# Two attention layers with mixture-of-experts: work moved between VectorE, ScalarE and GpSimd, and maxima split in two parts

**Trace summary.** The page is one execution under the profiler, slowest core; times in us unless marked ns, Lnnn a source line. Parts: engine busy times, 40 slices in busy tenths (PEclk is TensorE's granted clock), DMA queues, the critical chain, the costliest instruction groups (busy, mean ns, idle before and its releaser), DMA issues. The chain is left out here.

```text
span 1848.4 us, 44757 instructions
## 1 busy us (share of the span) xinstructions
PE 1509.7 (82%) x14491; PEld 1253.5 (68%) x14492; DVE 1165.4 (63%) x3254; ACT 707.4 (38%) x1516; POOL 724.4 (39%) x616
## 2 busy tenths in 40 slices
PE   3799988999982777844888888888752999999997
PEld 2677877788761566633566666666432999999996
DVE  4678876878762334334778888887752455555543
ACT  2344534444430111102354544554421444444443
POOL 4234333344233655553123333333235344446422
PEclk9899999999996999975799999999985999999998
DMA  2433333232214666651323332332225233333322
GB/s 89 106 83 102 95 86 97 81 105 79 80 36 137 115 120 112 115 104 54 99 78 109 92 111 81 110 83 82 71 69 177 59 69 91 91 89 85 87 46 40
DMA packets 211174, 167.03 MB, mean 90 GB/s; under 512 B 23042, under 2 KB 203620, under 8 KB 210788
## 3 DMA queue, kind: packets, MB, share of 16 engines
q1 hardware_dynamic: 179556, 124.56, 24.4%
q0 software_dynamic: 28416, 40.03, 11.7%
q10 hardware_dynamic: 3072, 0.79, 0.2%
HBM read 63.40 MB, written 50.51 MB: 62 GB/s over the span
## 5 line engine op out<-in xcount | busy, mean ns | idle before, releaser
L839 DVE TENSOR_REDUCE a_row_max<-a_scores 128x2 f32<-128x512 f32 x256 | 172.3, 683 | 53.3 <-PE a_scores L1455 49.7
L1693 POOL DMA_INDIRECT out_rows<-e_y,e_token x68 | 110.5, 1625 | 239.2 <-DVE e_y L1749 219.3
L1163 ACT ACTIVATE a_probs<-a_scores_t 128x384 f32<-128x384 f32 (+1 forms) x256 | 132.2, 546 | 163.6 <-PE a_scores_t L1470 82.1
L1163 ACT ACTIVATE a_w_rows<-a_scores_t 128x384 f32<-128x384 f32 (+1 forms) x256 | 138.7, 543 | 142.6 <-PE a_scores_t L1473 74.2
L1775 ACT ACTIVATE e_h<-e_h,t_up_bias 128x256 f32<-128x256 f32 x272 | 110.3, 444 | 206.2 <-PE e_h L1811 206.2
L685 POOL DMA_INDIRECT routed_rows_dram<-r_rows,r_slot x128 | 125.6, 981 | 96.4 <-issue 96.4
L1826 PE MATMUL e_y_bank<-e_down_hi,e_hidden_hi 128*128 128x256 f32 x544 | 157.9, 290 | 0.4 <-DVE e_hidden_lo L1722 0.3
L1811 PE MATMUL e_h<-e_xs_hi,e_up_hi 128*128 128x256 f32 x544 | 155.4, 286 | 1.8 <-DVE e_xs_lo L1714 1.6
L1811 PE MATMUL e_h<-e_xs_lo,e_up_hi 128*128 128x256 f32 x544 | 154.7, 284 | 0.0
L1811 PE MATMUL e_h<-e_xs_hi,e_up_lo 128*128 128x256 f32 x544 | 154.6, 284 | 0.0
L1826 PE MATMUL e_y_bank<-e_down_lo,e_hidden_hi 128*128 128x256 f32 x544 | 153.8, 283 | 0.0
(11 more groups left out here) (267 smaller groups left out, 4673.5 us busy)
## 6 DMA issues: line engine op xcount, KB each, us to landing
a_q_stack<-a_parts SPq DMA_DIRECT2D x384, 64.0 KB, 2.7
a_k_stack<-a_parts SPq DMA_DIRECT2D x384, 64.0 KB, 2.6
e_xs_rows<-routed_rows_dram SPq DMA_DIRECT2D x76, 258.0 KB, 3.2
a_ctx_rows<-in_ctx SPq DMA_DIRECT2D x32, 256.0 KB, 3.1
t_up<-in_L_ffn_W SPq DMA_DIRECT2D x8, 1024.0 KB, 5.0
t_down<-in_L_ffn_W SPq DMA_DIRECT2D x8, 1024.0 KB, 7.6
x_rows<-in_x SPq DMA_DIRECT2D x16, 256.0 KB, 3.1
x_mid_dram<-x_rows SPq DMA_DIRECT2D x16, 256.0 KB, 2.9
```

The costliest lines, as they stand in the source:

```text
L839: nc.vector.reduce_max(row_max[:, :, h], bank[:].rearrange("p (c t) -> p c t", c=TC), AX_X).then_inc(maxed, 1)
L1163: nc.scalar.activation(probs[h % NP][:, 0:width], scores_t[h % 2][:, 0:width], ACT.Exp).then_inc(probs_ready, 1)
L1693: pool.indirect_dma_start(out=x_acc, out_offset=bass.IndirectOffsetOnAxis(ap=token[p][:, c:c + 1], axis=0), in_=y[p][:, c, :], in_offset=N ...
```

**Timings so far.**

| | before |
|---|---|
| median of 3 runs | 1853.02 us (1850.38 to 1857.22) |
| profiled execution | 1850.12 us, its span 1848.4 us |
| first layer's attention, 150 to 450 us | PE busy 278.07, DVE 239.57, ACT 136.68, POOL 123.91 us; PEclk 0.98 |
| second layer's attention, 900 to 1350 us | PE busy 388.15, DVE 371.28, ACT 225.01, POOL 144.69 us; PEclk 0.99 |
| its steps | about 31 us in the first layer, 30.6 us in the second |
| wait of TensorE for the split maxima (L1321), first stretch | 7.4 us in 10 waits |
| mask row on DVE (L787), second layer | 416 ns each |

**Computes.**

```python
# x, ctx: (16, 256, 256); 16 heads of 16; 8 experts, top 2; valid_len is 69 for every batch
def _L0_xattn_ref(q, k, v, Wq, Wk, Wv, bv, Wo, bo):
    qh = (q @ Wq.T).reshape(Bq, Sq, N_HEADS, hd).transpose(0, 2, 1, 3)
    kh = (k @ Wk.T).reshape(Bq, Sq, N_HEADS, hd).transpose(0, 2, 1, 3)
    vh = (v @ Wv.T + bv).reshape(Bq, Sq, N_HEADS, hd).transpose(0, 2, 1, 3)
    scores = jnp.einsum('bhsd,bhtd->bhst', qh, kh) * scale
    mask = jnp.triu(jnp.ones((Sq, Sq), dtype=bool), k=0).at[0, 0].set(False)
    probs = jax.nn.softmax(jnp.where(mask, -jnp.inf, scores), axis=-1)
    out = jnp.einsum('bhst,bhtd->bhsd', probs, vh)
    return out.transpose(0, 2, 1, 3).reshape(Bq, Sq, HIDDEN_F) @ Wo.T + bo

def _L1_xattn_ref(query, key, value, valid_len, W_q, W_k, W_v, W_o):
    q, k, v = split_heads(query, W_q), split_heads(key, W_k), split_heads(value, W_v)
    scores = jnp.einsum('bqhd,bkhd->bhqk', q, k) / np.sqrt(hd)
    kmask = jnp.arange(S)[None, None, None, :] < valid_len[:, None, None, None]
    attn = jax.nn.softmax(jnp.where(kmask, scores, NEG), axis=-1)
    return jnp.einsum('bhqk,bkhd->bqhd', attn, v).reshape(B, S, D) @ W_o.T

x = x + jnp.tanh(g_xattn[0]) * _L0_xattn_ref(_layernorm(x), ctx, ctx, ...)
x = x + jnp.tanh(g_ffn[0]) * _L0_ffn_ref(_layernorm(x), ...)    # softmax gate, top 2 of 8 experts, a shared expert
x = x + jnp.tanh(g_xattn[1]) * _L1_xattn_ref(_layernorm(x), ctx, ctx, valid_len, ...)
x = x + jnp.tanh(g_ffn[1]) * _L1_ffn_ref(_layernorm(x), ...)    # normalised projection as gate, top 2 of 8 experts
```

**Patch.** In the first layer, ScalarE instead of VectorE copies k and v out of PSUM; the bias of v is no longer added to v but is multiplied by the output weights and added to the output bias, once, at the start. In both layers the maxima are split in two bf16 parts instead of three, with two VectorE operations instead of four, and go to the stack with one DMA instead of three; the split of the second half comes ahead of the shared expert's addition. In the second layer GpSimd instead of VectorE makes the two masks, a step earlier and for all 128 partitions, and the gate's slots come one head later (`GATE_AT` 2 instead of 1). `mark_chosen` shares a slot with `index_to_float`, which is a head earlier in the first layer. In both layers ScalarE copies the routing rows at head 10 of the next step instead of head 13, and evicts the turned routing rows at head 13 instead of 14. The constants `O_AT`, `V_AT`, `RANK_AT` and `CTX_AT` are 4, 6, 9 and 12, as before, and `MP` is 2.

```diff
                             sp.dma_start(k_stack[p][at:at + HD, hs, :], parts[p][:, KC + half, k, :]).then_inc(stacked[half][p], 16)
...
                         if not causal:
+                            need(sp, mask_done, i.at(2) + 1)
                             row = mask_row[p][STACK:STACK + 2, :].unsqueeze(1).to_broadcast((2, HH, S))
...
                 if i.has(-2 if soft else -1):
...
                 if isinstance(b, int) and b == 0:
...
                 nc.gpsimd.tensor_tensor(x_rows(b), x_rows(b), sh_down_bias[:].unsqueeze(1).to_broadcast((P, TC, D)), ALU.add).then_inc(sh_x_biased, 1)
+            def take_len(b):
+                nc.gpsimd.tensor_copy(len_now[:], lens_f[:, bass.ds(b, 1)]).then_inc(len_taken, 1)
+                pool.wait_ge(len_taken, b + 1)
+            def mark_valid():
+                nc.gpsimd.tensor_scalar(valid[:], iota_t[:], len_now[:, 0:1], None, ALU.is_lt).then_inc(valid_done, 1)
+            def mark_mask(p):
+                nc.gpsimd.tensor_scalar(mask_row[p][:], iota_t[:], len_now[:, 0:1], neg_col[:, 0:1], ALU.is_ge, ALU.mult).then_inc(mask_done, 1)
             def send_rows(i):
...
                     nc.gpsimd.tensor_tensor(rest[:], qk[:], parts[p][:, :, 0, :], ALU.subtract).then_inc(part_rest, 1)
+                if not causal and i.has(3):
+                    take_len(i.at(3))
                 if not soft and i.has(-2):
                     invert_norm(i)
+                if not causal and i.has(3):
+                    mark_valid()
+                    need(pool, stacked[1][i.par(3)], i.half(3) * 16 * STACK_DMAS)
                 if i.has(2):
...
                     nc.gpsimd.tensor_tensor(parts[p][:, :, 2, :], rest[:], parts[p][:, :, 1, :], ALU.subtract).then_inc(parts_ready, 1)
+                if not causal and i.has(3):
+                    mark_mask(i.par(3))
                 if i.has(-1):
...
                     if soft:
...
             dve.wait_ge(consts_ready, N_READY)
...
             if causal:
-                nc.vector.tensor_scalar(bo_rows[:], bo_rows[:], keep.tanh_gates[:, gate_col:gate_col + 1], None, ALU.mult).then_inc(bo_gated, 1)
+                for m in range(KC):
+                    src = ctx_rows[1][:, 0, m * P:(m + 1) * P].rearrange("p (half n d) -> p half n d", half=2, d=HD)
+                    for half in range(2):
+                        last = nc.vector.tensor_copy(bv_rows[:, m, :, half, :], src[:, half])
+                last.then_inc(bv_spread, 1)
             else:
...
             ln_apply(0, 0)
+            if causal:
+                dve.wait_ge(bv_mixed, 1)
+                nc.vector.tensor_tensor(bo_rows[:], bo_rows[:], stage[1][:, D:2 * D], ALU.add).then_inc(bo_summed, 1)
+                dve.wait_ge(bo_summed, 1)
+                nc.vector.tensor_scalar(bo_rows[:], bo_rows[:], keep.tanh_gates[:, gate_col:gate_col + 1], None, ALU.mult).then_inc(bo_gated, 1)
             dve.wait_ge(r_consts_ready, 1)
             dve.wait_ge(r_loaded, 16 * N_LOADS)
...
             def evac_k(i):
...
                 need(dve, part_rest, b)
-                if causal:
-                    dve.wait_ge(k_done, b + 1)
-                    nc.vector.tensor_copy(qk[:, KC:2 * KC, :].rearrange("p c s -> p (c s)"), stage[0][:]).then_inc(k_ready, 1)
-                else:
-                    n = bass.ds(b, 1)
-                    nc.vector.tensor_scalar(valid[:], iota_t[:], lens_f[:, n], None, ALU.is_lt).then_inc(valid_done, 1)
-                    if i.has(0):
-
-                        dve.wait_ge(stacked[1][p], i.half(2) * 16 * STACK_DMAS)
-                    nc.vector.tensor_scalar(mask_row[p][STACK:STACK + 2, :], iota_t[STACK:STACK + 2, :], lens_f[STACK:STACK + 2, n],
-                                            neg_col[STACK:STACK + 2, :], ALU.is_ge, ALU.mult).then_inc(valid_done, 1)
-                    dve.wait_ge(valid_done, 2 * b + 2)
-                    dve.wait_ge(k_done, b + 1)
-                    nc.vector.tensor_tensor(qk[:, KC:2 * KC, :], stage[0][:].rearrange("p (c s) -> p c s", c=KC),
-                                            valid[:].unsqueeze(1).to_broadcast((P, KC, S)), ALU.mult).then_inc(k_ready, 1)
+                dve.wait_ge(valid_done, b + 1)
+                dve.wait_ge(k_done, b + 1)
+                nc.vector.tensor_tensor(qk[:, KC:2 * KC, :], stage[0][:].rearrange("p (c s) -> p c s", c=KC),
+                                        valid[:].unsqueeze(1).to_broadcast((P, KC, S)), ALU.mult).then_inc(k_ready, 1)
             def invert_dens(i, d, m, part):
                 b = i.at(d)
...
                 b, p = i.at(1), i.par(1)
...
                 need(dve, pv_done, (b - 1) * GROUPS)
-                out = v_pad[p][:, PAD:].rearrange("p (n w) -> p n w", w=VW)[:, :, 0:HD]
-                src = stage[1][:].rearrange("p (n w) -> p n w", w=HD)
-                if causal:
-                    nc.vector.tensor_tensor(out, src, bv_rows[:].rearrange("p c (h w) -> p (c h) w", w=HD), ALU.add).then_inc(v_ready, 1)
-                else:
-                    nc.vector.tensor_copy(out, src).then_inc(v_ready, 1)
+                nc.vector.tensor_copy(v_pad[p][:, PAD:].rearrange("p (n w) -> p n w", w=VW)[:, :, 0:HD],
+                                      stage[1][:].rearrange("p (n w) -> p n w", w=HD)).then_inc(v_ready, 1)
             def turned_lo(i, out, bank, hi_done, ready):
...
                 dve.wait_ge(max_hi, n)
-                nc.vector.scalar_tensor_tensor(out=max_rest[:, :, hs], in0=row_max[:, :, hs], scalar=-1.0, in1=max_parts[:, :, half, 0, :],
-                                               op0=ALU.mult, op1=ALU.subtract).then_inc(max_r1, 1)
-                dve.wait_ge(max_r1, n)
-                nc.vector.tensor_copy(max_parts[:, :, half, 1, :], max_rest[:, :, hs]).then_inc(max_mid, 1)
-                dve.wait_ge(max_mid, n)
-                nc.vector.tensor_tensor(max_parts[:, :, half, 2, :], max_rest[:, :, hs], max_parts[:, :, half, 1, :],
-                                        ALU.subtract).then_inc(max_ready, 1)
+                nc.vector.scalar_tensor_tensor(out=max_parts[:, :, half, 1, :], in0=row_max[:, :, hs], scalar=-1.0,
+                                               in1=max_parts[:, :, half, 0, :], op0=ALU.mult, op1=ALU.subtract).then_inc(max_ready, 1)
             def route_stats(i):
                 b = i.at(-1)
...
                     invert_dens(i, -1, 1, 0)
...
                     divide(i, -1, 1)
-                if i.has(2):
+                if not causal and i.has(2):
                     evac_k(i)
...
                         row_maxima(i, h)
-                    if h == 2 and not soft and i.has(-2):
+                    if h == GATE_AT + 1 and not soft and i.has(-2):
                         floor_ss(i)
-                    if h == 3 and i.has(-2):
+                    if h == GATE_AT + 2 and i.has(-2):
                         if not soft:
...
                         pick_top(i)
-                    if h == 4 and i.has(-2):
+                    if h == GATE_AT + 3 and i.has(-2):
                         pick_index(i)
-                    if h == 5 and i.has(-2):
+                    if h == GATE_AT + 4 and i.has(-2):
                         index_to_float(i)
...
-                    if h == 6 and i.has(-2):
+                    if h == GATE_AT + 4 and i.has(-2):
                         mark_chosen(i)
...
-                    if h == 7 and i.has(1):
+                    if not causal and h == V_AT + 1 and i.has(1):
                         evac_v(i)
...
                         turned_lo(i, xn_t, stage[0], xn_hi_done, xn_t_ready)
...
                     if h == 10 and i.has(-2):
...
                         ln_stats(i.at(4), i.half(4), i.par(4))
...
                     if h == 12 and i.has(4):
...
                         divide(i, 0, 0)
+                if i.has(1):
+                    split_max(i, 1)
                 if soft and i.has(-2):
                     add_shared(i)
-                if i.has(1):
-                    split_max(i, 1)
             pipeline(dve, step, B, FIRST, LAST, HEAD, TAIL)
...
                 need(act, part_rest, b)
                 nc.scalar.activation(qk[:, 0:KC, :].rearrange("p c s -> p (c s)"), stage[0][:], ACT.Copy, scale=scale).then_inc(q_ready, 1)
+            def evac_k(i):
+                b = i.at(2)
+                act.wait_ge(k_done, b + 1)
+                nc.scalar.activation(qk[:, KC:2 * KC, :].rearrange("p c s -> p (c s)"), stage[0][:], ACT.Copy).then_inc(k_ready, 1)
+            def evac_v(i):
+                b, p = i.at(1), i.par(1)
+                act.wait_ge(v_done, b + 1)
+                need(act, pv_done, (b - 1) * GROUPS)
+                nc.scalar.activation(v_pad[p][:, PAD:].rearrange("p (n w) -> p n w", w=VW)[:, :, 0:HD],
+                                     stage[1][:].rearrange("p (n w) -> p n w", w=HD), ACT.Copy).then_inc(v_ready, 1)
             def cut_hi(i):
...
                 act.wait_ge(q_ready, b + 1)
...
```

(101 more changed lines are left out.)

8 lines of the change are left out of this document (5 added, 3 removed).

**Effect.** Change in run time: -2.6%.

| | before | changed |
|---|---|---|
| median | 1854.43 us (1850.38 to 1857.22, 4 runs) | 1806.8 us (1800.76 to 1809.59, 4 runs) |
| ratio to before | 1 | 0.974 [0.9708, 0.9773] |
| ratio on another chip, 5 runs | 1 (1849.27 us) | 0.974 [0.9716, 0.9764] (1801.31 us) |
| span of the profiled execution | 1848.4 us | 1807.8 us |

What follows compares the result with a forecast made beforehand. TensorE sets the pace in both attention layers, so only its short waits, plus what shortens at the ends, can be won. 28 + 19 - 3 = 44 us, rounded down to 41: 1812 us, range 1792 to 1840.

Steps and rivals of the forecast that it cites:

- The second layer's term: Second attention layer: shorter TensorE waits for the routing-row copy and k eviction; 1.9 us a step kept, 15 steps, 28 us.
- the first layer's: First attention layer: VectorE sheds evictions and two operations per maxima split, shortening the maxima wait; 1.2 us, 16 steps, 19 us.
- two waits of 2.3 us a step: Second layer, TensorE: wait for ScalarE's routing-row copy (1.2 us a step) and for VectorE's k eviction (1.1) both go.
- The forecast's last step down, from 44 to 41 us: Whole kernel: the summed gain of 44 us rounded down to 41 for waits that turn up elsewhere.
- The rival: Both layers: in-order ScalarE blocks and delays exponentials, Pool's masks delay k; about 1865 us; slower by over 0.5%: 0.05.

**Why the forecast came out right, and where its terms were off.**

The forecast was 1812 us and the kernel took 1806.8; the direction, the range and the total of 41 us (47.6 measured) held. The second layer's term was right in its waits and too large; the first layer's was right in size by luck.

**The main cause.** The kernel is faster because TensorE waits less at the seams, where one step of the pipeline turns into the next, and the largest single part of that is the split of the row maxima in two parts instead of three. Put back to three parts with three DMAs it took 1828 us (ratio 0.9877 instead of 0.974), 25 us more, over half of the whole gain. About 20 of them belong to the two VectorE operations left out at each split: with three parts and one DMA it took 1822 us (0.9849), with VectorE 20 us busier and the matmuls and copies of the maxima as long as before. At the second of the two splits in a step, these operations stand at the end of VectorE's list, ahead of the turned maxima for which TensorE waits before it can project k; without them steps are 0.5 us shorter in the first layer and 0.6 us in the second. The forecast counted these operations only in the first layer, and within a term that it gave mostly to evictions. How much a part is worth depends on what else has changed: one DMA instead of three, put alone into the kernel before, won 20 us, and taken out of the changed kernel beside three parts it cost only about 5.

**Second layer, 28 us forecast.** Measured from its first to its last q eviction (ScalarE's copy of the projected q, one a step): 22.3 us, 1.4 us a regular step where 1.9 were forecast. That TensorE's wait for the turned routing rows (17.2 us) would go was right. ScalarE's DMA issue was one half of it and the slots the other: the kernel before with one DMA instead of three has 9.6 us of that wait left and is 1.1% faster; the changed kernel with only the old slots has 9.6 us of it too and is 0.3% slower. That the wait for k's eviction (16.1 us) would go was right as well. Either of its two cures is enough: with the masks back on VectorE and the gate at the second head the wait is gone too, and with the gate undone and the masks on GpSimd 1.7 us of it are left. The masks back on VectorE still cost 12 us (1813 us); what grew there was the wait for row maxima (31.4 us against 23.9). The forecast took 0.42 us for each mask; one took that (416 ns), the other 345 ns. The gate's move to the second head, to which the forecast also gave that wait, was worth nothing: undone, the kernel took 1797.5 us (0.971, interval overlapping that of 0.974), and the drain of the pipeline is 5 us shorter. TensorE's wait for row maxima grew from 13.9 to 24.6 us, but it is 12.4 us with the gate undone, at steps of the same length, so its growth doesn't explain the 0.5 us a step that the forecast had too much. That term was sized by what was kept of two waits of 2.3 us a step; which part of them other waits took up stays open.

**First layer, 19 us forecast, 21.5 measured, for other reasons.** The forecast let the evictions that VectorE sheds (0.69 and 0.68 us) shorten the wait for maxima. With them back on VectorE the kernel took 1804.8 us (0.9741): they are worth nothing, since VectorE then waits 12.0 us less for TensorE's scores in 300 us, for 11.4 us more work. The failed step was to read a wait of 13.9 us as spread over all steps. 7.8 us of it were two waits in two steps of 35.6 and 37.1 us, where the others took 30.1. Those two steps gave 13.9 of the 21.5 us. The rest is 0.7 us a step, 0.5 of it from the maxima. That the sum came near is luck.

**The two long steps** came, by all that was tried, of where VectorE's loop ended in its program. At the jump back it stood still for 3.25 us with nothing to wait for, TensorE then idled 3.81 us and came back with a granted clock of 0.73 over 5 us. Memsets that bring the changed kernel's loop to the same end (instruction 632) bring both steps back, at 33.7 to 33.9 us, 4.3 to 4.5 us each over the regular ones; 15 memsets that leave it ending at 606 do not. In the kernel before the two steps were 5.5 and 7.0 us over its regular ones, so 9 of these 12.5 us are shown to come of the loop's end and the rest is not explained. The change made VectorE's program shorter, and this came with it, in no term of the forecast. That the instructions are fetched anew there is an inference: packets of one instruction queue appear in that stretch only in the kernels that have the gap (8 or 7 of them in 100 us), and the profile doesn't say which engine they are for. The Trainium skill ("Trainium Architecture — The Big Picture", The software stack) has the instruction streams moved to each engine's memory when the program is loaded; these traces show instruction packets moving during the run (42 on that queue between 100 and 1700 us in the changed kernel).

**The rest.** The start was 2.2 us longer, 3 forecast, for mixing the bias into the output bias. The forecast's last step down, from 44 to 41 us, had no row behind it. The rival, that ScalarE in order would hold up exponentials, did not show: TensorE's wait for them in the second layer fell from 7.2 to 3.0 us.

**What stays open.** Of the 20.7 us between the profiled spans with three parts (one DMA) and with two, 10.0 lie between the first and last q eviction of the first layer, 6.6 in the second's and 4.1 elsewhere, where profiles of one kernel also differ by some us. Why the wait for maxima is twice as long with the gate at head 2 wasn't followed further, and the new place of the second split, ahead of the shared expert's addition, was not tried alone. Where between 619 and 632 the loop's end begins to matter was not tried.

**What to carry to other kernels.**

Before a wait is multiplied by the number of steps, list the steps' lengths: two outliers can hold half of it, and their cause is another one. Take operations out of the chain that ends in front of the slowest engine at a step's seam rather than off an engine that is merely busy: operations that kept VectorE busy for 20 us in all were worth 20 us there (two of 0.18 us at each split of the maxima), evictions of 16 us in all, elsewhere in its list, nothing. Two cures for one wait don't add up, and when a wait is gone by one of them (fewer operations ahead of it on VectorE), the other (the later gate) may only cost. And a wait that grows need not cost: TensorE's for row maxima was 12 us or 24 us with steps of the same length.

**What the runs showed of the hardware.**

- VectorE stood still for 3.3 to 4.1 us at the jump back of a loop that ended at instruction 632 of its program, in each of two passes, and not for one that ended at 619 or earlier. Neither length (235 to 250 instructions without the gap, 250 and 276 with it) nor the beginning (356 and 382 with it, 356 without) decided.
- Such a gap costs more than itself: 3.25 us on VectorE, then TensorE at a granted clock of 0.73 for 5 us, made a step 5.5 us longer; a gap of 4.14 us made one 4.5 us longer.
- Three DMAs issued by ScalarE for one set of rows, 4 KB each, take it 2.0 to 2.1 us; one DMA with the same rows (12 KB) takes 0.73 to 0.75 us, one with two thirds of them (8 KB) 0.64 to 0.66 us.
- A one-input comparison of 128x256 f32 took GpSimd 921 ns and VectorE 350 ns, by the profile.
